# A fused perceiver block on one core: the mask branch turned round, the second query split moved, and the tail after attention reordered

### What is the reference?

```python
# 1: cross attention, 16 heads of 8
q = layernorm(x) @ Wq.T + bq;  k = ctx @ Wk.T + bk;  v = ctx @ Wv.T + bv
x = x + softmax(q @ k.T / sqrt(8) + mask) @ v @ Wo.T + bo     # mask: 1x1x128x2048, all zero here

# 2: gated scan, with W_in and W_out divided by max(largest singular value, 1)
u = exp(log_gamma) * layernorm(x) @ Win_n.T
delta_raw, b_raw, c_raw = split(layernorm(x) @ Wp.T + bp)
delta = softplus(delta_raw + delta_bias);  alpha = softplus(alpha_log)
a = minimum(exp(-delta * alpha), 1 - 1e-4);  b = tanh(b_raw);  c = tanh(c_raw)
p = a*a + c*c;  r = b*b;  q = a*b
lam = 0.5 * (p + r + sqrt((p - r)**2 + 4*q*q + 1e-12))
scale = maximum(sqrt(lam + 1e-12), 1);  a, b, c = a/scale, b/scale, c/scale
z[t] = a[t] * z[t-1] + b[t] * u[t];  x = x + (c * shifted(z)) @ Wout_n.T

# 3: feed forward, hidden width 512, weights replaced by mean(abs(w)) * sign(w)
x = x + gelu(layernorm(x) @ w1b.T + b1) @ w2b.T + b2
```

### What was edited?

On TensorE the condition is turned round: the copy without mask now stands first, and each copy is followed by its own copy of the tail. The mask's flag is made a little earlier (before the fifth value projection, and before the layer norm moments on DVE). The second query split moves from units 5 and 6 to units 9 and 11, and its stores and loads on SyncE from before the weight loads to behind the loads of pairs 5 and 6. In the tail the sum p + r moves from GpSimd to DVE, ScalarE takes the tanh of c before the exponential and that of b behind it, DVE scales the input later, one tiny Gelu is issued before the last layer norm's copies, and TensorE does matmuls of ones into a scratch bank in four places (8, 16, 6 and 8 of them).

```diff
+    WARM_LN2, WARM_Y, WARM_Y0, WARM_LN3 = 8, 16, 6, 8
@@ SyncE
-            sp.wait_ge(once("q_parts_ready"), 2)
-            for part in range(PARTS):
-                store_q(sp, part, rest_tokens)
             sp.dma_start(w1_nat[:, :, :], w1.rearrange("(a p) d -> p a d", p=P)).then_inc(ld["mlp"], 16)
...
             store_chunk(EARLY)
-            sp.wait_ge(once("q_stored"), 16 * 6)
-            load_q(sp, rest_tokens, once("q_loaded"))
             for i in range(4, ALL_PAIRS):
...
                 load_pair(i)
+                if i == 5:
+                    sp.wait_ge(once("q_parts_ready"), 2)
+                    for part in range(PARTS):
+                        store_q(sp, part, rest_tokens)
+                elif i == 6:
+                    sp.wait_ge(once("q_stored"), 16 * 6)
+                    load_q(sp, rest_tokens, once("q_loaded"))
@@ TensorE
+            def keep_busy(bank, n):
+                for _ in range(n):
+                    pe.matmul(ps[:, bank, 0:P], ones[:, :], ones[:, :], start=True, stop=True)
...
-            with pe.If(any_mask > 0):
-                attend(True)
-            with pe.Else():
-                attend(False)
-            pe.wait_ge(o_ready, B)
...
+            with pe.If(any_mask < 1):
+                attend(False)
+                finish()
+            with pe.Else():
+                attend(True)
+                finish()
@@ TensorE, in finish(): the tail as before, with
+                keep_busy(TURN, WARM_LN2)
                 for h in range(2):
                     pe.wait_ge(once("ln_ready"), 2 * h + 2)
                     turn_half(h, xn, once("ln_turned"))
...
+                pe.wait_ge(once("scale_ready"), 1)
+                keep_busy(TURN, WARM_Y)
                 for h in range(2):
                     pe.wait_ge(once("yhat_ready"), h + 1)
                     by_token(h, Y, q_r1, wT[:, W_OUT, :], once("y_done"))
+                    keep_busy(TURN, WARM_LN3 if h else WARM_Y0)
@@ ScalarE: tanh of c, exponential, square of c, then
+            for h in range(2):
+                gate_tanh(h, 0)
...
                 act.activation(G_L[:, cols(h)], G_L[:, cols(h)], ACT.Sqrt).then_inc(once("scale_ready"), 1)
+            act.activation(sv[:, 8:9], ones[:, 0:1], ACT.Gelu)
@@ GpSimd
-            for h in range(2):
-                gp.wait_ge(once("p_ready"), h + 1)
-                gp.wait_ge(once("r_ready"), h + 1)
-                gp.tensor_tensor(G_S[:, cols(h)], G_P[:, cols(h)], G_R[:, cols(h)], ALU.add
-                                 ).then_inc(once("s_ready"), 1)
@@ DVE
+            mask_magnitude()
+            flag_mask()
             dve.wait_ge(ld["x_rest"], 16)
             moments((1, 2, 3))
-            mask_magnitude()
-            flag_mask()
...
-                if u == 0:
+                if u == 1:
                     normalise_x((1, 2, 3), 1)
...
-                elif u == 5:
+                elif u == 9:
                     split_q(rest_tokens, 4)
-                elif u == 6:
+                elif u == 11:
                     split_q_rest(rest_tokens, 4)
...
+            each("s_ready", lambda h, t: dve.tensor_tensor(G_S[:, t], G_P[:, t], G_R[:, t], ALU.add))
...
             each("lam_ready", lambda h, t: dve.tensor_scalar(G_L[:, t], G_L[:, t], 1.0, None, ALU.max), "own")
+            for h in range(2):
+                scale_input(h)
```

More of the change, by code:

```diff
@@ L340, in _ @@
             pe.wait_ge(once("ones_ready"), 1)
-            for _ in range(WARM_UP):
-                pe.matmul(ps[:, 7, 0:P], ones[:, :], ones[:, :], start=True, stop=True)
+            def keep_busy(bank, n):
+                for _ in range(n):
+                    pe.matmul(ps[:, bank, 0:P], ones[:, :], ones[:, :], start=True, stop=True)
+            keep_busy(7, WARM_UP)
             pe.wait_ge(ld["ident"], 16)
@@ L407, in _ @@
             turn_ctx(4, 5)
-            pe.wait_ge(v_ready, 4)
-            project_v(7, 4)
             pe.wait_ge(once("ones_ready"), 2)
@@ L415, in _ @@
             t.then_inc(once("mask_summed"), 1)
+            pe.wait_ge(v_ready, 4)
+            project_v(7, 4)
             pe.wait_ge(once("mask_flag_ready"), 1)
@@ L698, in attend @@
                 turn_out(ALL_PAIRS - 1).then_inc(turned, 1)
-            pe.wait_ge(once("k_ones_ready"), 1)
-            pe.wait_ge(once("ident_bf_ready"), 1)
-            pe.wait_ge(once("pads_ready"), 2)
-            with pe.If(any_mask > 0):
-                attend(True)
-            with pe.Else():
-                attend(False)
-            pe.wait_ge(o_ready, B)
             def turn_half(h, src, s):
@@ L719, in by_token @@
                 t.then_inc(s, 1)
-            for h in range(2):
[L722 to L761, removed]
+            def finish():
+                pe.wait_ge(o_ready, B)
+                for h in range(2):
+                    turn_half(h, o_nat, once("oN_turned"))
+                for h in range(2):
+                    pe.wait_ge(once("oNT_ready"), h + 1)
+                    by_token(h, PROJ, xnT, wT[:, W_O, :], once("attn_done"))
+                keep_busy(TURN, WARM_LN2)
+                for h in range(2):
+                    pe.wait_ge(once("ln_ready"), 2 * h + 2)
+                    turn_half(h, xn, once("ln_turned"))
+                for h in range(2):
+                    pe.wait_ge(once("lnT_ready"), h + 1)
+                    pe.matmul(bank(h, RAW_DELTA)[:, 0:HALF], wT[:, W_P, :], xnT[:, cols(h)], start=True, stop=True
+                              ).then_inc(once("ssm_done"), 1)
+                for h in range(2):
+                    for i in range(2):
+                        t = pe.matmul(bank(h, RAW_BC)[:, HALF * i:HALF * i + HALF], wT[:, W_P + 1 + i, :],
+                                      xnT[:, cols(h)], start=True, stop=True)
+                    t.then_inc(once("ssm_done"), 1)
+                for h in range(2):
+                    pe.matmul(bank(h, RAW_U)[:, 0:HALF], wT[:, W_IN, :], xnT[:, cols(h)], start=True, stop=True
+                              ).then_inc(once("ssm_done"), 1)
+                pe.wait_ge(once("scale_ready"), 1)
+                keep_busy(TURN, WARM_Y)
+                for h in range(2):
+                    pe.wait_ge(once("yhat_ready"), h + 1)
+                    by_token(h, Y, q_r1, wT[:, W_OUT, :], once("y_done"))
+                    keep_busy(TURN, WARM_LN3 if h else WARM_Y0)
+                for h in range(2):
+                    pe.wait_ge(once("ln_ready"), B + 2 * h + 2)
+                    turn_half(h, xn, once("ln_turned"))
+                for h in range(2):
+                    pe.wait_ge(once("lnT_ready"), 2 + h + 1)
+                    for i in range(HB):
+                        t = pe.matmul(bank(h, HIDDEN + i // 2)[:, HALF * (i % 2):HALF * (i % 2) + HALF], w1T[:, i, :],
+                                      xnT[:, cols(h)], start=True, stop=True)
+                        if i % 2 == 1:
+                            t.then_inc(once("h_done"), 1)
+                for h in range(2):
+                    for i in range(HB):
+                        pe.wait_ge(once("gelu_ready"), HB * h + i + 1)
+                        for b in halves[h]:
+                            t = pe.matmul(bank(h, OUT)[:, P * (b % 2):P * (b % 2) + P],
+                                          probs[:, i, 0, P * b:P * b + P], w2T[:, i, :],
+                                          start=(i == 0 and b % 2 == 0), stop=(i == HB - 1), skip_group_check=True)
+                    t.then_inc(once("mlp_done"), 1)
@@ L764, in _ @@
+            pe.wait_ge(once("k_ones_ready"), 1)
+            pe.wait_ge(once("ident_bf_ready"), 1)
+            pe.wait_ge(once("pads_ready"), 2)
+            with pe.If(any_mask < 1):
[4 more added lines that the diff above has]
+                finish()
         @block.scalar
@@ L938, in _, with gate_tanh @@
                 act.activation(SP_LN[:, cols(h)], SP_EXP[:, cols(h)], ACT.Ln, bias=1.0).then_inc(once("sp_ln_ready"), 1)
+            def gate_tanh(h, i):
+                act.wait_ge(once("ssm_done"), 2 + h + 1)
+                act.activation((G_B, G_C)[i][:, cols(h)], bank(h, RAW_BC)[:, HALF * i:HALF * i + HALF], ACT.Tanh,
+                               bias=vec[:, BP0 + 1 + i:BP0 + 2 + i]).then_inc(once("tanh_ready"), 1)
             for h in range(2):
[L940 to L943, removed]
+                gate_tanh(h, 1)
             act.wait_ge(once("small_ready"), 2)
@@ L950, in _ @@
             for h in range(2):
-                act.wait_ge(once("tanh_ready"), 2 * h + 2)
+                act.wait_ge(once("tanh_ready"), h + 1)
                 act.activation(G_CC[:, cols(h)], G_C[:, cols(h)], ACT.Square).then_inc(once("cc_ready"), 1)
+            for h in range(2):
+                gate_tanh(h, 0)
+            for h in range(2):
+                act.wait_ge(once("tanh_ready"), 2 + h + 1)
                 act.activation(G_R[:, cols(h)], G_B[:, cols(h)], ACT.Square).then_inc(once("r_ready"), 1)
@@ L1400, in _ @@
```

(18 more changed lines are left out.)

### What did one profiled run look like?

One profiled execution on the slowest core, in us unless ns is written; L12 is line 12 of the kernel. 1 busy time (PEld: TensorE's weight loads), 2 busy tenths in 40 slices (PEclk: granted clock), 3 DMA queues, 4 the chain that ended last, 5 costly groups with the idle time before them and its releaser, 6 DMA issues.

```text
span 309.7 us, 9686 instructions
## 1 busy us (share of the span) xinstructions
PE 263.8 (85%) x3919; PEld 186.7 (60%) x3919; DVE 225.7 (73%) x407; ACT 209.8 (68%) x440; POOL 105.0 (34%) x226
## 2 busy tenths in 40 slices
PE   7863969999999979999999999999999997630266
PEld 6551635667667656767677777777777664420256
DVE  5854596778787998777888888878888941458941
ACT  3650555878788858878787888788788786294042
POOL 5454095664333333344333344531111110104210
PEclk9996996999999999999999999999999999595559
DMA  7897428965424331432313232212232000000001
GB/s 225 283 262 211 136 30 251 236 205 145 129 81 119 101 126 35 137 100 77 113 61 112 92 116 89 61 63 61 61 87 67 30 3 2 2 1 0 0 0 34
DMA packets 21082, 30.57 MB, mean 99 GB/s; under 512 B 4272, under 2 KB 15052, under 8 KB 20908
## 3 DMA queue, kind: packets, MB, share of 16 engines
q1 hardware_dynamic: 17708, 28.00, 30.0%
q0 software_dynamic: 624, 1.06, 1.6%
q10 hardware_dynamic: 2704, 0.85, 1.2%
HBM read 22.43 MB, written 7.47 MB: 97 GB/s over the span
## 4 chain that ended last, share of the span: by engine, by line
PE 67%; DVE 12%; DMA 6%; issue 5%; POOL 4%; ACT 4%; SPq 1%; ACTq 0%; POOLq 0%; DVEq 0%
PE ps L482 19%; PE ps L465 16%; PE ps L450 7%; PE ps L575 5%; PE ps L346 3%; DVE pmax L1262 3%; DMA k_rows<-k_parts_dram 3%; PE ps L493 3%; PE ps L536 3%; PE ps L528 2%; PE ps L750 2%; PE ps L357 2%; DMA x_sb<-in_x_dram 1%; DMA k_parts_dram<-k_parts 1%; PE ps L758 1%
## 5 line engine op out<-in xcount | busy, mean ns | idle before, releaser
L1262 DVE TENSOR_REDUCE pmax<-ps 128x2 f32<-128x1024 f32 x128 | 156.3, 1224 | 43.9 <-PE ps L450 42.6
L842 ACT ACTIVATE probs<-ps 128x512 f32<-128x512 f32 x256 | 139.3, 595 | 20.9 <-PE ps L465 19.4
L465 PE MATMUL ps<-q_max,k_rows 59*128 59x128 bf16 x1024 | 89.8, 219 | 0.4 <-ACT probs L842 0.2
L482 PE MATMUL ps<-probs,v_all 128*9 128x128 f32 x2048 | 80.9, 276 | 0.7 <-ACT probs L842 0.7
L450 PE MATMUL ps<-k_rows,q_all 56*128 56x512 bf16 x256 | 68.1, 391 | 8.0 <-issue 4.9
L465 PEld LDWEIGHTS ps<-q_max,k_rows 59*128 59x128 bf16 x1024 | 56.9, 95 | 25.3 <-ACT probs L842 6.8
L1070 POOL CAST max_cols<-negmax 128x2 bf16<-128x2 f32 x32 | 6.2, 193 | 135.9 <-DVE negmax L1268 135.9
L482 PEld LDWEIGHTS ps<-probs,v_all 128*9 128x9 f32 x2048 | 43.4, 90 | 14.7 <-ACT probs L842 1.2
L450 PEld LDWEIGHTS ps<-k_rows,q_all 56*128 56x128 bf16 x256 | 22.9, 94 | 9.9 <-issue 7.1
L775 ACT ACTIVATE v_all<-ps 128x256 f32<-128x256 f32 (+1 forms) x24 | 10.9, 456 | 11.9 <-PE ps L536 8.0
L717 PE MATMUL ps<-wT,q_r 128*128 128x128 f32 x8 | 2.4, 461 | 18.6 <-DVE q_r L1440 18.6
(11 more groups left out here) (185 smaller groups left out, 346.0 us busy)
## 6 DMA issues: line engine op xcount, KB each, us to landing
k_rows<-k_parts_dram SPq DMA_DIRECT2D x59, 192.0 KB
k_parts_dram<-k_parts SPq DMA_DIRECT2D x16, 384.0 KB, 3.8
ctx_buf<-in_ctx_dram SPq DMA_DIRECT2D x16, 256.0 KB, 5.8
k_rows<-k_parts_dram SPq DMA_DIRECT2D x59, 32.0 KB
mask_sb<-in_mask_1x1xSxS_ff_dram SPq DMA_DIRECT2D x1, 1024.0 KB, 8.1
q_all<-q_rows_dram SPq DMA_DIRECT2D x2, 336.0 KB
k_rows<-k_parts_dram POOLq DMA_DIRECT2D x3, 192.0 KB, 4.0
q_rows_dram<-q_parts SPq DMA_DIRECT2D x2, 288.0 KB, 3.3
```

What stands on the lines that cost most here:

```text
L465: t = pe.matmul(dst, k_rows[rows, i % 4, at:at + P], q_max[rows, i % 2, :], start=not masked, stop=True, skip_group_check=masked)
L482: t = pe.matmul(ps[at:at + HEAD_COLS, 6, 0:P], v_all[:, KT * (i // PAIRS) + 4 * c + j, first + HEAD_COLS * h: first + HEAD_COLS * h + HEAD ...
L842: act.activation(probs[:, u % CHUNKS, h, :], ps[:, 4 + h, :], ACT.Exp).then_inc(probs_ready, 1)
L1262: dve.tensor_reduce(pmax[:, i % 2, :, c], ps[:, bank:bank + 2, :], AX.X, ALU.max).then_inc(pmax_ready, 1)
```

### How long did it take before?

| | before |
|---|---|
| time, median of 3 runs (lowest to highest) | 315.28 us (312.28 to 318.48) |
| the profiled execution: time, span | 311.56 us, 309.7 us |
| busy: PE, DVE, ACT, POOL | 85%, 73%, 68%, 34% |
| chain that ended last, by engine | PE 67%, DVE 12%, DMA 6%, issue 5%, POOL 4%, ACT 4% |
| granted PE clock, 20 to 30, 30 to 40, 40 to 50 us | 0.76, 0.90, 0.78 |
| granted PE clock, 80 to 250 us | 1.00 |
| granted PE clock, 265 to 272, 272 to 280 us | 0.58, 0.86 |
| granted PE clock, 280 to 290, 290 to 298, 298 to 310 us | 0.50, 0.50, 0.85 |

### Faster or slower?

Run time went down by 3.5%.

| | before | after |
|---|---|---|
| median (lowest to highest) | 314.93 us (312.28 to 318.48) | 303.91 us (301.69 to 307.12) |
| ratio after to before, 95% interval | | 0.9654 (0.9544 to 0.9763) |
| the profiled execution: time, span | 311.56 us, 309.7 us | 307.12 us, 305.3 us |

The kernel is about 11 us faster. The profiled execution of the changed kernel happened to be the longest of its four: its granted clock was 0.944 in the mean, that of the shortest (span 299.8 us) 0.972. So the two traces stand only 4.4 us apart, and have to be compared stage by stage.

A forecast was written before the change was run, and what follows sets the result against it. The prediction took TensorE's chain of matmuls to bound most of the span. Its terms, 3 + 3.5 + 0.5 + 1.5 - 0.5 = 8 us off 315.3, gave 307.3 us, between 302.5 and 312.5.

The forecast's parts named there:

- the branch: TensorE's front: "issue" stretches of 1.95 and 2.59 us read as code fetch after the jump; 4.5 us can go, 3 counted.
- the tail: End of kernel: gate sum off GpSimd 0.5 us net; faster hidden matmuls, shorter turns and table load off the path 1.5.
- The query split: Between maxima TensorE needs, operations of 0.84 and 0.85 us; moving it also starts weight and pair 4's loads sooner: 3.5 us.
- the normalised tokens: At the front, their late arrival was to cut the branch's gain from 4.5 us to the 3 counted.
- The gates: Tail: without GpSimd's 3.54 us sum the first scale comes about 1 us earlier, two input scalings precede the reciprocal: 0.5 net.
- The last stretch: Tail: sixteen hidden matmuls 4.1 us for 5.38; with shorter turns and the table load off the path, 1.5 us gained.
- The closing jump: At the end TensorE must jump over the masked copy, partly beside the output store: 0.5 us cost.
- The strongest way to the other side: Fetch stalls come whichever copy stands first, the late split delays the second batch, the closing jump costs 2 us: 317 us.

### Why was the prediction right, and where its sizes were off?

The forecast was 307.3 us (302.5 to 312.5) by a sum of 8 us gained; measured were 303.91 us, a ratio of 0.9654 (0.9544 to 0.9763) to the kernel before. The direction, and the places of the gain, were right. The sizes of the terms were not, and it is partly luck that the sum came within 3.4 us: the branch was counted some 2 us too high, the tail 1.4 to 2.2 too low.

**Main cause.** Two parts carry most of the gain, in about equal shares: the second query split taken out from between the first maxima on DVE, and the reordered tail with its matmuls of ones. Between the traces of the two kernels the stage with the split (from the first key scores, the scores made again with keys in rows, to the ninth unit's product with the values) falls from 21.18 to 18.68 us, and the tail (from the last copy of attention output to the last addition) from 45.52 to 43.00. With the split alone put back on DVE the kernel took 308.35 us (ratio to the kernel before 0.9867), with the split and its DMAs put back 308.29 (0.9878); with the tail as before 308.07 (0.9803); the changed kernel took 303.91 (0.9654). That is 4.4 and 4.2 us by the medians. These ratios are known to 1 to 3% either way, so the whole times alone would not settle it; the stages do, since between fixed points of the program they repeat to a few hundredths of a microsecond wherever the clock stays up.

**The query split (3.5 us forecast, 4.4 by the medians; 2.5 in the two traces, 4.2 where the clock stays up).** The reason given was delay: its operations stand between maxima that TensorE needs, and the load of the next pair's keys waits for its stores. Both waits are there, but the step left out the clock. TensorE's longest wait for a maximum in the kernel before, and in the changed kernel:

```profile
43.62 0.39 PE L450 MATMUL ps<-k_rows,q_all 56*128 56x512 bf16 x2 [1.87 <-DVE pmax L1262]
```

```profile
40.58 0.39 PE L457 MATMUL ps<-k_rows,q_all 56*128 56x512 bf16 x2 [0.61 <-DVE pmax L1277]
```

In the three traces with the split early (the kernel before, and the two with it put back), TensorE waits 0.72 and 1.85 to 1.87 us for two maxima, and the granted clock falls to 0.50, the 1.2 GHz level, within the second wait or up to 2.1 us behind it, and stays there for 6.8 us. In the five with the split late the second wait is 0.61 us, and the clock stays at 1.00 in three and falls for 3.4 us in two. From the first key scores to the ninth unit's product this stage takes 21.2 us in the kernel before, 17.0 with the split late and the clock up, 18.7 with the split late and the clock down for a while.

So 3.4 us at 0.50 cost 1.7 us here; by that rate 6.8 us would cost 3.4, an estimate, which covers all of the 2.9 us that the split alone, put back on DVE, adds to this stage (19.9 for 17.0). By this estimate most of the price is the clock and not the delay, which the late split has too: in the changed kernel TensorE waits 1.00 us, at 46 to 47 us, for a sum that stands behind it on DVE. The fall came in three of three traces with the long wait; how often it comes is not shown by one trace of each kernel. The Trainium skill, page "TensorE: Matmul & The Clock Gate", section "Part 1: The HAM clock gate", says that the throttled clock is the default and that activity releases it. By that rule a wait can cost the clock on top of its own length; these three traces agree, with 6.8 us at 0.50 beside waits that sum to 2.6 us.

**The turned branch (3 us forecast; by the whole times 1 or less).** The step said that 4.5 us of "issue" are the fetch of a copy that a jump reaches, and that 3 of them can go. The first half is right: with the masked copy first and the flag late, the stall is there (4.18 us with the keys already landed); with either one changed it is gone. The size was wrong. The kernel with both undone took 304.95 us, 1.0 us more than the changed kernel, and by the ratios to the kernel before (0.9651 for 0.9654) no more; its key projection starts 1.9 us later than the changed kernel's (28.06 for 26.12), its first key scores 0.9 us later, and 1.5 to 2.1 us later than in the other runs. Less than about 1.1 us can't be told from one trace here: the first key scores start between 37.1 and 38.2 us in three traces whose code is the same up to there.

What was forecast beyond that was lost in two ways. First, the stall overlaps with a wait: making the flag earlier puts the layer norm's moments behind it on DVE and so delays GpSimd's loads of the keys, and these land at 25.00 us where they had landed at 23.61. It was these keys, and not the normalised tokens as forecast, that took back part of the gain; for the tokens TensorE waits 0.03 us in the changed kernel, and 0.3 at most in the other runs. Second, the clock: it is at 0.50 for 6.8 us from 24 or 25 us on in both kernels, and what lay partly under the stall now lies on work. Behind the start of the key projection there are 2.8 us of it in the kernel before and 5.0 in the changed kernel. So the 3.1 us gained up to the key projection (29.19 to 26.12) are 1.8 at the first key scores (40.01 to 38.23).

Either of the two edits alone would have done: with the copies in their old order and the early flag the kernel took 303.67 us, with the new order and the late flag 303.76. The Trainium skill, page "Runtime: NRT & Kernel Launch", section "Instruction fetch mechanics", says that a taken branch out of the fetched window forces a DMA fetch and stalls; the traces agree, and add that the stall costs nothing where the engine waits for data anyway.

**The tail (2 us forecast, 4.2 by the medians, 3.4 by the traces).** From the last copy of attention output to the last addition it takes 45.5 and 46.5 us in the two traces with the old tail, 42.0 to 43.1 in the six with the new one. Cut at three more points, in us:

| stretch | before | tail as before, rest new | after |
|---|---|---|---|
| last copy to first absolute value on ScalarE | 8.56 | 9.33 | 8.87 |
| to the first reciprocal | 14.85 | 14.86 | 14.00 |
| to the first turn of the last layer norm | 11.70 | 11.69 | 11.69 |
| to the last addition | 10.41 | 10.61 | 8.44 |

The gates gain 0.85 us, where 0.5 was counted, as the new order saves 3.5 us of GpSimd's sum but puts the input's scaling ahead of the reciprocal. The last stretch gains 2.0 to 2.2 us, where 1.5 was counted: its sixteen matmuls take 3.62 us for 5.38 to 5.57, where the ones keep TensorE busy from 282 us on and the clock is at 1.00 from 288 us instead of 0.50, and a table load of 1.28 us has moved into a gap. No run has the ones without the new order or the new order without the ones, so their shares are read from the trace and not shown by an experiment. The stretch between, nearly all on DVE, didn't move, as TensorE's clock can do nothing for it. The first stretch varies with the clock at the end of attention, from 7.9 to 9.3 us among the traces. In it the first eight ones also cost something: they run at half clock for most of their 3.42 us in the changed kernel's trace, and the first turn of the layer norm starts 0.52 us behind its operand, for 0.06 in the kernel before.

**The closing jump (0.5 us cost forecast, none measured).** From the start of the last addition to the end of the span it is 2.7 us before (309.7 less 307.02), 2.7 after (305.3 less 302.62), and 2.7 with the copies in the old order, where nothing is left to jump over.

**The strongest way to the other side** (317 us: the fetch stays, the late split delays the second batch, the jump holds the end) came true in none of its three parts; the second batch is not waited for in the changed kernel's chain.

What stays open: the terms sum to 9.6 us by the medians, against 11.0 measured. By the three stages (to the first key scores, to the ninth unit's product, the tail) the changed kernel's trace gains 6.8 us on that of the kernel before, the trace with the flag late alone 8.3 and that with the copies in their old order alone 10.1; the three differ in how long the clock is at 0.50 in these stages. No run undoes the move of the tokens' normalisation from the first unit to the second, and the kernel with the old order of copies and the late flag still reaches its first key scores 0.9 us before the kernel before. The difference to 11.0 is within the spread of the kernel before, whose executions took 311 to 324 us with mean clocks from 0.928 down to 0.894.

### What carries over to other kernels?

A short wait ahead of dense matmul work can cost more than its length, because the granted clock can fall with it (here 6.8 us at 0.50 beside waits of 2.6 us); so work that only later stages need (here a split for the next batch) goes behind the first full run of the pipeline, not into its start. A stall that a change removes is worth what remains when the next wait behind it has been counted: ask when the data arrive, and whether the change itself delays them. Where executions of one kernel differ by 2%, cut the traces at fixed points of the program: stages away from the clock's falls repeated here to a few hundredths of a microsecond.

### What did the runs show of the hardware that was not expected?

The same wait has different consequences in different executions. Near 110 us TensorE waits 2.23 to 2.25 us in every trace (until 107.7 at the earliest and 114.7 at the latest), for a copy on DVE that stands behind four sign operations on the weights. In the kernel before, and in three of the experiments, the clock stays up, and from the ninth unit's product with the values to the last copy of attention output it takes 200.29 to 200.31 us. In the changed kernel's trace, and in two of the experiments, the clock falls before this wait is over, for some 6.8 us (0.83 from 105 to 125 us), and the stage takes 202.7 to 202.8 us; in one more it falls behind the wait for about half as long, and the stage takes 201.6. The stretch in the changed kernel's trace (window and its length in us, busy time of PE, PEld, DVE, ACT and POOL, then granted clock, DMA share, GB/s):

```profile
108.00:110.00 2.00, 0.21 (x8) 0.00 (x0) 2.00 (x4) 0.55 (x2) 0.02 (x1) 0.91 0.28 96
110.00:112.00 2.00, 1.55 (x10) 1.33 (x11) 1.52 (x4) 0.30 (x1) 0.00 (x0) 0.50 0.47 133
112.00:114.00 2.00, 2.00 (x29) 1.23 (x27) 1.29 (x2) 1.42 (x4) 0.00 (x0) 0.50 0.00 0
114.00:116.00 2.00, 2.00 (x27) 1.23 (x23) 1.32 (x2) 1.12 (x3) 1.53 (x6) 0.50 0.04 8
116.00:118.00 2.00, 2.00 (x32) 1.40 (x31) 0.73 (x1) 1.23 (x3) 0.95 (x1) 0.88 0.00 0
```

and in the kernel before, around its own wait of 2.24 us:

```profile
112.00:114.00 2.00, 0.50 (x16) 0.21 (x8) 2.00 (x4) 0.84 (x2) 0.31 (x1) 1.00 0.16 47
114.00:116.00 2.00, 1.26 (x15) 1.01 (x15) 1.81 (x4) 0.51 (x2) 0.00 (x0) 1.00 0.58 176
116.00:118.00 2.00, 2.00 (x45) 1.28 (x44) 1.93 (x3) 2.00 (x5) 0.39 (x2) 1.00 0.02 6
```

The work of this stage is the same in all eight (only the stores and loads of the later query come earlier in two), so 2.4 us come or go there with the clock alone. The kernel's waits at the front work alike: with the wait of 0.61 us for a maximum, TensorE runs 3.4 us at half clock in two of the five traces that have it, and none in the other three.
